# Cross-attention with four heads on 128 rows, 512-column score products, and its LayerNorm inside its own block

### What is the reference?

```python
q = (layernorm(x) @ wq + bq)      # 16 heads of 8, 256 queries a batch item
k = (ctx @ wk + bk)               # ctx: 1601 keys x 96 a batch item
v = (ctx @ wv + bv)
scores = einsum('bhqd,bhkd->bhqk', q, k) / sqrt(8)
out = einsum('bhqk,bhkd->bhqd', softmax(scores), v)
x = x + tanh(g_xattn[0]) * (out @ wo + bo)
...                               # top-2 mixture of experts, a second cross-attention, a two-layer local-attention transformer
```

### Which lines change?

It is all in the cross-attention.

- Tiles: a group's four heads lie on 128 rows of one `k4` tile, 32 rows a head, three terms (high x high, query low, key low) in place of four. `q4` holds each group twice, with the other head of a 64-row half at zero, so that a score product is 64 rows x 512 query columns: two a step, where there were four of 256 columns. Placing a group's keys takes 12 DMAs in place of 16.
- The order of a step beside an `M` unit: maxima product of half 0, scores of half 1, maxima product of half 1, scores of half 0.
- Group 0's keys take 4 products (`G`) in place of 8; group 1's queries (`H`) come by product too.
- LN1's block goes away; its work and the first context turning are units of the stream. `LEAD` goes from 6 to 4, `PLACES` is new, weights for the first products are loaded by ScalarE's queue, the context is read with 12 neighbouring keys a partition.
- The shift's high part is a second reduction and no longer a copy; GpSimd's memsets (now of tiles half the size) are all in one row, early.

```diff
-UNITS_PER_GROUP = QP * TB * (KCH - 1) + 1
-SHIFT_AT, LEAD, VALUES_AFTER = 0.5, 6, 0.6
+STEPS = 2 * TB * (KCH - 1) + 1
+LEAD = 4
+SHIFT_AT, VALUES_AFTER = 0.3, 0.9
-PLACES = {("H", 0): (-2.8, 2.8), ("Q", 0): (0.1,), ("G", 0): (-3.0, -1.5, 1.6, 9.2), ("G", 1): (3.6, 5.6, 7.2, 9.5),
-          ("K", 0): (1.2, 3.2, 4.6, 6.3), ...
-          ("V", 0): (10.3, 11.3, 12.3, 13.6), ("T", 1): (14.3, 14.8, 15.3, 15.8), ("K", 1): (16.2, 16.6, 17.2, 17.6), ...
+PLACES = {("T", 0): (-8.0, -7.9, -7.8, -7.7), ("X", 0): (-7.4, 0.2), ("H", 0): (-6.6, 7.3),
+          ("G", 0): (-7.0, 0.3, 4.6, 6.6), ("Glow", 0): (-6.0, 0.9, 5.3),
+          ("K", 0): (1.1, 2.1, 3.1, 4.1), ("Klow", 0): (1.6, 2.6, 3.6), ("Q", 0): (5.6,),
+          ("V", 0): (8.6, 9.6, 10.6, 11.6), ("T", 1): (19.1, 21.1, 23.1, 25.1),
+          ("K", 1): (28.1, 31.1, 34.1, 37.1), ("Klow", 1): (28.6, 31.6, 34.6), ("V", 1): (44.1, 48.1, 52.1, 56.1)}
...
-        self.k4 = [s.sb(f"k4_{i}", [P, QP, NK], F32R) for i in range(SLOTS)]
-        self.q4 = [s.sb(f"q4_{i}", [P, H1 // 2, S], F32R) for i in range(B)]
+        self.k4 = [s.sb(f"k4_{i}", [P, NK], F32R) for i in range(KEY_TILES)]
+        self.q4 = [s.sb(f"q4_{i}", [P, NQ, 2, S], F32R) for i in range(B)]
...
         def _(pool):
+            ...
+            pool.wait_ge(a.e["rows_done"], DIRECT_KEYS + DIRECT_QUERIES)
+            for i in range(DIRECT_KEYS, KEY_TILES):
+                pool.memset(k4[i][:].bitcast(F32), 1.0).then_inc(a.e["k4_filled"], 1)
+                pool.wait_ge(a.e["k4_filled"], i)
+            pool.memset(q4[0][:, DIRECT_QUERIES:NQ].bitcast(F32), 0.0).then_inc(a.e["q4_zeroed"], 1)
+            ...
...
         def _(pe):
-            pe.wait_ge(a.e["weights_in"], a.WEIGHTS)
+            pe.wait_ge(a.e["made"], 1)
+            a.keep_warm(pe, o_ps, 14)
...
             def tops_and_scores(u, bank, step):
                 tops(u, bank, 0)
                 may_score(step)
-                score(step, 0, 1)
-                score(step, 1, 1)
-                score(step, 0, 0)
+                scores_of(step, 1)
                 tops(u, (bank + 1) % len(side), 1)
-                score(step, 1, 0).then_inc(score_full, 1)
+                scores_of(step, 0).then_inc(score_full, 1)
...
-                        high, low = shift_parts[n % 2][:, :, :, 0, :], shift_parts[n % 2][:, :, :, 1, :]
-                        dve.tensor_copy(high, both).then_inc(shift_split, 1)
+                        dve.tensor_reduce(shift[n % 2][:], maxima[n % 2][:], X, ALU.max, negate=True).then_inc(shift_neg, 1)
+                        dve.tensor_reduce(high, maxima[n % 2][:], X, ALU.max, negate=True).then_inc(shift_split, 1)
...
-            layer_norm(k, "ln1", before=a.first_columns, beside=a.more_columns)
```

More of the change, by code:

```diff
@@ L206 @@
 HI_OF_Q, LO_OF_Q = 0, HD1
[L207 to L208 removed]
+TERMS = 3
+Q_LOW, K_LOW = 1, 2
+SHIFT_ROW = TERMS * HD1
 KCH = -(-NK // BANK)
@@ L341, in keys_placed @@
-    def keys_placed(self, eng, g):
[L343 to L401, removed]
@@ new lines, with place_keys @@
+    BIASES, WEIGHTS = 16 * 2, 16 * 4
+    PLACED_A_GROUP = QP * TERMS
+    def place_keys(self, eng, g, half, part):
+        src = (self.k_hi, self.k_lo)[part][g // NQ]
+        for j in range(2 * half, 2 * half + 2):
+            row = (QH * (g % NQ) + j) * HD1
+            for t in ((K_LOW,) if part else (0, 1)):
+                eng.dma_start(self.k4[g % KEY_TILES][QUAD * j + t * HD1:QUAD * j + (t + 1) * HD1, :].bitcast(F32),
+                              src[row:row + HD1, :].bitcast(F32)).then_inc(self.k4_in[g % KEY_TILES][half], 16)
@@ new lines, in keys_placed, with place_queries @@
+    def keys_placed(self, eng, g):
+        placed = g // KEY_TILES + (g % KEY_TILES >= DIRECT_KEYS)
+        for half in range(2):
+            eng.wait_ge(self.k4_in[g % KEY_TILES][half], 16 * self.PLACED_A_GROUP * placed)
+    def place_queries(self, eng, parts, b, half):
+        first = DIRECT_QUERIES if b == 0 else 0
+        for j in range(2 * half, 2 * half + 2):
+            for t in range(TERMS):
+                src = parts[t == Q_LOW][:, b * S:(b + 1) * S].rearrange("(h j d) n -> j d h n", h=NQ, j=QH)
+                eng.dma_start(self.q4[b][QUAD * j + t * HD1:QUAD * j + (t + 1) * HD1, first:NQ, j % 2, :].bitcast(F32),
+                              src[j, :, first:NQ, :]).then_inc(self.q4_in[b][half], 16)
@@ new lines, with key_rows @@
+    QUERIES_PLACED = 16 * 2 * TERMS
+    def key_rows(self, dve):
+        dve.wait_ge(self.e["rows_zeroed"], 3)
+        dve.wait_ge(self.e["wk_in"], self.FIRST_KEYS)
+        for h in range(DIRECT_KEYS):
+            to = self.wk_rows[:, h, :].rearrange("p (j c) -> p j c", j=QH)
+            src = self.head_columns(self.wk, h).unsqueeze(2).broadcast_to([DC + 1, QH, TERMS, HD1])
+            dve.tensor_copy(to[:, :, 0:TERMS * HD1].rearrange("p j (t d) -> p j t d", d=HD1), src)
+            dve.memset(to[DC:DC + 1, :, SHIFT_ROW:SHIFT_ROW + 2], 1.0).then_inc(self.e["rows_done"], 1)
@@ new lines, in query_rows @@
+    def query_rows(self, dve):
+        dve.wait_ge(self.e["wq_in"], self.FIRST_QUERIES)
+        for h in range(DIRECT_QUERIES):
+            for weight, rows in ((self.wq, self.wq_rows), (self.bq_row, self.bq_rows)):
+                to = rows[:, h, :].rearrange("p (j c) -> p j c", j=QH)
+                src = self.head_columns(weight, h).unsqueeze(2).broadcast_to([weight.shape[0], QH, TERMS, HD1])
+                ins = dve.tensor_copy(to[:, :, 0:TERMS * HD1].rearrange("p j (t d) -> p j t d", d=HD1), src)
+            ins.then_inc(self.e["rows_done"], 1)
@@ L440, in keep_warm, with head_columns @@
+    def head_columns(self, weight, h):
+        return weight[:, QH * HD1 * h:QH * HD1 * (h + 1)].rearrange("p (j d) -> p j d", d=HD1)
     def keep_warm(self, pe, to, times):
         for i in range(times):
-            pe.matmul(to[:, 0:P], self.k.ident[:], self.k.ident[:], start=True, stop=True)
+            pe.matmul(to[:, i % 2 * P:(i % 2 + 1) * P], self.k.ident[:], self.k.ident[:], start=True, stop=True)
     def turn_context(self, pe, to, b, c):
@@ L482, in stage_one @@
         shift = [s.sb(f"shift{i}", [P, TB, QH]) for i in range(2)]
-        shift_parts = [s.sb(f"shift_parts{i}", [P, TB, 2, 2, QP], F32R) for i in range(2)]
+        shift_parts = [s.sb(f"shift_parts{i}", [P, TB, QH, 2], F32R) for i in range(2)]
         shift_rows = [s.sb(f"shift_rows{i}", [2 * QH, S], F32R) for i in range(2)]
@@ L488, in stage_one @@
         o_cols = s.sb("o_cols", [P, S])
-        score_ps = [s.ps(f"score{i}", [P, QH * S]) for i in range(2)]
+        stats = s.sb("stats", [P, NT, 6])
+        mean, half_sum, spread, square, half_var, var, power, rstd = (
+            s.sb(n, [P, NT]) for n in ("mean", "half_sum", "spread", "square", "half_var", "var", "power", "rstd"))
+        xn = s.sb("xn", [P, NT, D])
+        score = [s.ps(f"score{i}", [P, 2 * BANK]) for i in range(2)]
+        side = [s.ps(f"side{i}", [P, BANK]) for i in range(3)]
         o_ps = s.ps("o", [P, BANK])
-        side = [s.ps(f"side{i}", [P, BANK]) for i in range(3)]
         sem = s.sem
-        spare_full, o_cleared, v9_done = sem("spare_full"), sem("o_cleared"), sem("v9_done")
+        spare_full, v9_done = sem("spare_full"), sem("v9_done")
         score_full, probs_done, pv_done = sem("score_full"), sem("probs_done"), sem("pv_done")
@@ L506, in stage_one, with reader @@
         first_tiles = [u[1:] for u in stream if u[0] == "G"]
-        def reader(u, i=0):
+        def reader(u, half=0):
             what, n, c = u
@@ L512, in reader @@
                 return first_k_done, first_tiles.index((n, c)) + 1
-            return {"H": (first_q_done, c + 1), "Q": (q_done, 1),
+            return {"H": (first_q_done, c + 1), "Q": (q_done, 1), "X": (xnT_done, c + 1),
                     "T": (ctxT_done, KCH * n + c + 1), "K": (klo_done, KCH * n + c + 1), "V": (v9_done, KCH * n + c + 1),
-                    "M": (max_done, 2 * (UNITS_PER_GROUP * n + c) + i + 1), "F": (shift_done, n + 1), "N": (o_normed, n + 1),
+                    "M": (max_done, 2 * (STEPS * n + c) + half + 1), "scores": (probs_done, n + 1),
+                    "F": (shift_done, n + 1), "N": (o_normed, n + 1),
                     "W": ((ocols_done, y_done)[c % 2], n + 1)}[what]
         def top_unit(c):
-            return (c // (TB * (KCH - 1)), c % TB, c // TB % (KCH - 1)) if c < UNITS_PER_GROUP - 1 else None
-        banks = side + [score_ps[i][:, j * BANK:(j + 1) * BANK] for i in range(2) for j in range(2)]
-        first_scores = stream.index(("scores", 0, 0))
+            return (c % 2, c // 2 % TB, c // (2 * TB)) if c < STEPS - 1 else None
+        banks = side + [score[i // 2][:, i % 2 * BANK:(i % 2 + 1) * BANK] for i in range(4)]
+        LOWS, WARM = 5, 1
+        first_scores, first_tops = stream.index(("scores", 0, 0)), stream.index(("M", 0, 0))
         def walk():
@@ L538, in walk @@
                 else:
-                    yield u, use, fill % len(side)
```

(167 more changed lines are left out.)

272 lines of the change are left out of this document (112 added, 160 removed).

### Where does the old version spend its time?

The page is one execution under the profiler, slowest core; times in us unless marked ns, Lnnn a source line. Parts: engine busy times, 40 slices in busy tenths (PEclk is TensorE's granted clock), DMA queues, the critical chain, the costliest instruction groups (busy, mean ns, idle before and its releaser), DMA issues. The chain is left out here.

```text
span 506.2 us, 8734 instructions; the slowest of 8 cores (496.5 to 506.2 us)
## 1 busy us (share of the span) xinstructions
PE 418.4 (83%) x3211; PEld 291.3 (58%) x3211; DVE 328.4 (65%) x729; ACT 277.6 (55%) x532; POOL 140.2 (28%) x185
## 2 busy tenths in 40 slices
PE   8895999999899999579989858966359988378986
PEld 7333555554455543358878747954237776246875
DVE  4379678999799940365466565635976535995435
ACT  2362577878677889344343333435456745449543
POOL 3439626524320000140000140005762011780000
PEclk9798899999899999769999977996799999788999
DMA  5322525325212000195000000000000000000000
GB/s 93 91 45 53 87 65 122 78 55 126 61 18 58 2 3 1 51 280 150 24 1 2 0 1 1 2 1 0 0 1 1 1 2 1 0 0 1 2 1 22
DMA packets 20956, 19.02 MB, mean 38 GB/s; under 512 B 13199, under 2 KB 18376, under 8 KB 20914
## 3 DMA queue, kind: packets, MB, share of 16 engines
q1 hardware_dynamic: 17202, 12.06, 9.5%
q0 software_dynamic: 3712, 6.41, 6.1%
HBM read 11.84 MB, written 0.79 MB: 25 GB/s over the span
## 5 line engine op out<-in xcount | busy, mean ns | idle before, releaser
L906 DVE TENSOR_REDUCE a1m_maxima<-a1m_side 128x1 f32<-128x512 f32 (+1 forms) x208 | 126.0, 665 | 19.4 <-PE a1m_side L674 18.9
L848 ACT ACTIVATE a1m_probs<-a1m_score 128x1024 f32<-128x1024 f32 (+1 forms) x104 | 106.3, 1025 | 29.3 <-PE a1m_score L737 28.7
L674 PE MATMUL a1m_side<-a_k,a_q 64*128 64x512 f32 (+1 forms) x256 | 76.0, 419 | 4.0 <-DMA a_k<-a_k_lo 3.5
L737 PE MATMUL a1m_score<-a_q,a_k 64*128 64x256 f32 (+1 forms) x416 | 73.8, 311 | 0.0
L768 PE MATMUL a1m_o<-a1m_probs,a_v 128*9 128x256 f32 (+1 forms) x832 | 65.1, 385 | 2.8 <-ACT a1m_oT L855 1.3
L674 PEld LDWEIGHTS a1m_side<-a_k,a_q 64*128 64x128 f32 x256 | 39.2, 189 | 47.1 <-issue 23.7
L737 PEld LDWEIGHTS a1m_score<-a_q,a_k 64*128 64x128 f32 (+1 forms) x416 | 46.9, 183 | 7.9 <-issue 7.9
L1994 ACT ACTIVATE arena<-tr_score,tr_bias_s,tr_q_factor_s 128x128 f32<-128x128 f32 (+1 forms) x64 | 30.1, 496 | 3.3 <-DVE tr_bias_s L2070 3.2
L338 POOL DMA_DIRECT2D a_k<-a_k_hi x28 | 14.3, 519 | 60.3 <-ACT a1m_shift_rows L823 53.0
L1818 POOL TENSOR_TENSOR tr_part_a_s<-tr_qk_rows_s,t_rot_a 128x512 f32<-128x512 f32 x16 | 23.9, 1518 | 18.5 <-ACT tr_qk_rows_s L1980 15.5
L161 POOL MEMSET ln_power<- 128x4 f32 x4 | 0.4, 104 | 101.4 <-POOLq L91 101.3
(11 more groups left out here) (316 smaller groups left out, 934.0 us busy)
## 6 DMA issues: line engine op xcount, KB each, us to landing
arena<-in_L_ffn_W_dram POOLq DMA_DIRECT2D x16, 128.0 KB, 4.0
t_wqkv<-in_L_ffn_wqkv_dram SPq DMA_DIRECT2D x2, 768.0 KB
a_k<-a_k_hi SPq DMA_DIRECT2D x28, 50.0 KB
a_k<-a_k_hi POOLq DMA_DIRECT2D x28, 50.0 KB, 2.4
a_k<-a_k_lo POOLq DMA_DIRECT2D x28, 50.0 KB, 3.5
a_k<-a_k_lo SPq DMA_DIRECT2D x28, 50.0 KB
m_w<-in_L_ffn_W_dram SPq DMA_DIRECT2D x1, 1364.0 KB, 7.4
a_ctx<-in_ctx_dram SPq DMA_DIRECT2D x2, 576.0 KB
```

Of the source, the lines that this page charges most:

```text
L674: mm = pe.matmul(side[bank][:, j * width:(j + 1) * width], q4[b][rows, h0 // 2 + p, qt * P:(qt + 1) * P], k4[n % SLOTS][rows, p, at:at + w ...
L737: return pe.matmul(score_ps[step % 2][0:n, cols], k4[g % SLOTS][rows, p, t * P:t * P + n], q4[b][rows, h0 // 2 + p, :], start=True, stop=True)
L848: act.activation(probs[step % NPB][0:n, :], score_ps[step % 2][0:n, :], ACT.Exp, scale=float(HD1) ** -0.5).then_inc(probs_done, 1)
L906: dve.tensor_reduce(to, from_, X, ALU.max).then_inc(max_done, 1)
```

### What were the times without the change?

| | |
|---|---|
| device time, median of 3 runs | 515.45 us (514.99 to 522.82) |
| span of the profiled execution, slowest core | 506.2 us (cores 496.5 to 506.2) |
| busy over the span: TensorE matmul / VectorE / ScalarE / GpSimd | 83% / 65% / 55% / 28% |
| granted TensorE clock, mean of the two dies | 0.922 / 0.924 |
| instructions of the profiled core | 8734 |

### What happened to the run time?

New time over old: 1.042, so slower.

The changed kernel takes 536.8 us (median; 530.9 to 564.9) beside 515.2 us before: a ratio of 1.042, 95% interval 1.032 to 1.052. It is slower by 21.6 us by the medians; 494.5 was forecast. Some runs are slower ones, with one die at a lower clock (564.9 us among them): the medians include them and the ratios leave them out, so it is the ratios that compare kernels.

A forecast was written before the change was run, and what follows sets the result against it. The prediction took VectorE's maxima to bound the steady state, leaving gains only ahead of the first exponential: 7 + 4 + 6 + 6 = 23 us, less 1 to 3, so 515.45 - 21 = 494.5 us, range 487 to 504.

The forecast's parts named there:

- a gain of 23 us ahead of the first exponential: Ahead of the first exponential: gains of 7, 4, 6 and 6 us, less 1 to 3 for preparing units beside exponentials.
- Steps 138 to 141 us: Steady state of the cross-attention: the 104 exponentials, 140.7 us before, take 138 to 141, as the 208 reductions stay.
- Wide products bring little in steady state.: Score products in steady state: fewer and wider ones are TensorE work beside VectorE and should bring little.
- The way named for a slower outcome: Steps: 512-column products hold up the other half's maxima product, 0.3 us on each of 104 steps, 31 us; time 526.
- First maximum 6 to 7 us earlier.: Head: without the block change and products waiting for all weights, first maximum at 12 to 13 us, gain 6 to 7.
- Group 0's pass 4 us shorter: Group 0's pass in the head: 20 to 21 us in place of 24.6 with 4 key products, gain 4.
- The 6.26 us cast goes.: After group 0's pass: a reduction in place of the cast, and memsets that end early, give back 6 us.
- The shorter lead gives 6 us.: Before the first exponential: 4 units of lead take about 6 us where 6 units took 12.7, gain 6.

### Why was the prediction wrong?

The forecast was 494.5 us, from a gain of 23 us ahead of the first exponential and steps that stay at 138 to 141 us. The kernel took 536.8 us, 21.6 more than before by the medians (ratio 1.042). Both halves failed: in the mean of the eight cores the stretch from the first to the last exponential took 167.8 us where it had taken 140.3, and the first exponential came 0.6 us earlier (58.5 beside 59.1), not 21.

The main cause is the order of TensorE's in-order stream: the change puts the output copy of a group, the shift's transfer and the key products where TensorE must wait for ScalarE or a DMA, and its clock falls to 1.2 GHz in and behind these waits. With three of these orders put right (a unit of maxima between a key product and the product for its low part; a lead of 6 units; the output copy one step up, with the products with the values) and the new tiles and wide products kept, the kernel was 0.8% slower than before (ratio 1.008, interval 1.004 to 1.013) in place of 4.2%, its median 22.5 us below the changed kernel's. That is four fifths of the loss, and by the end of the stage 22.0 of 27.0 us. What was left of the change gave no gain.

- *"Steps 138 to 141 us, since VectorE holds them and its work is the same."* This step failed. VectorE's work is indeed the same (0.665 us a reduction in both), and an undisturbed step takes 1.22 us in both. But it was read as if nothing else could become the limit: the steps took 167.8 us. All three waits stood in the source. A group's output was copied after the second exponential of the next group, no longer the first: 9.6 us, by the run that moved it back together with the products with the values. The lead of 4 units left the shift's four DMAs on one queue, behind key transfers, too little time: about 5.7 us, by difference. And the second batch item's context, keys and values were prepared between exponentials: 7.8 us of steps, by the run that moved them ahead, for 4.9 us of head.
- *Wide products bring little in steady state.* Right: cut in two again they gave 538.5 us, and steps of 167.5 us. The way named for a slower outcome, wide products that hold up the maxima, was the wrong one, though its 526 lay on the right side.
- *First maximum 6 to 7 us earlier.* 4.4 us on the profiled cores (19.18 to 14.77), 2.0 in the mean of the eight. The term was mis-sized: one core's trace had been taken for all, and that core had the latest first maximum of the eight (the others 15.3 to 18.1 us).
- *Group 0's pass 4 us shorter, with 4 key products in place of 8.* This step failed too, and it used up the gain of the head: the pass became 12.7 us longer, 37.3 in place of 24.6 us. Fewer products were counted, not what lies between them: the low product directly behind its key product made TensorE wait for ScalarE each time, and with the clock at 1.2 GHz the period was 4.36 us, where the two reductions need 1.3. With a unit of maxima in between the period was 2.20 us and the first exponential came 7.3 us earlier. The Trainium skill says in "PSUM — Partial Sum Buffer", section "Engine vs sequencer instructions", that matmuls start and complete in program order. The trace agrees: the maxima product starts at 21.59 us, right behind a low product that waited for ScalarE until 20.90, while VectorE had read the banks by 19.36.
- *The 6.26 us cast goes.* Right: the reduction in its place takes 0.18 us and the subtraction behind it 1.05. In the trace before, the cast (43.82 to 50.08) covers three GpSimd memsets (43.95 to 50.06). The Trainium skill, "SBUF — State Buffer", section "Terms", has VectorE and GpSimd contend for an exclusive port pair; the trace agrees in time, though no run here put the memsets elsewhere by themselves.
- *The shorter lead gives 6 us.* Right at the first exponential (6.3 us from the next group's first maximum, before 12.7), and paid back at later groups, which the sum left out.

The clock took a large part, and the sum had no term for it. TensorE was at 1.2 GHz for 61 us of this stage, before the change for 11.5, with the low products apart 45 and with all three orders put right 32. The Trainium skill, "TensorE: Matmul & The Clock Gate", section "HAM oscillation — how this bites in real kernels", describes such a fall behind waits, there for DMA; the trace agrees in that the low clock went as the waits were taken out. What it costs shows in cores that ran the same order with the clock falling earlier or later: group 0's pass took 30.0 us with 10 us at 1.2 GHz and 35.9 to 38.1 us with 28 to 33, and a key unit 2.82 us at 2.4 GHz and 4.36 at 1.2. By this the clock makes about 9 of the 13.2 us by which that pass grew in the mean. In the steps, a line through the cores of the four kernels whose steps take 167.5 to 168.6 us gives, in most groups, 0.4 us for each us at 1.2 GHz, so that the 24.1 us more of low clock make about 10 of the 27.5 us; both are estimates. The waits are there without it: on cores of these kernels that stayed at 2.4 GHz the last four groups took 19.4, 18.6, 18.1 and 14.4 us, before the change 18.3, 17.2, 16.6 and 13.6. Dummy products that kept the clock at 2.4 GHz in the head left the first exponential at 58.4 us, but they took TensorE's time as well: the first maximum came 2.8 us later, and a key unit took 3.50 us.

Open: with the three orders and the second batch item's places put back, the steps still take 144.8 us (before 140.3), most of it in two groups. The first group took 22.5 us, before 19.9, with 6.5 us at 1.2 GHz. The fourth took 23.0 us, before 20.1; beside it the trace of that kernel has VectorE idle 5.53 us ahead of the first maximum of the sixth group. GpSimd issued that group's keys only behind the expert weights (116.6 to 122.7 us), before the change ahead of them. No run changed this order.

### What carries over to other kernels?

An engine with idle time is not free to be given waits: where one instruction stream feeds two others in order, every unit that needs a copy by another engine wants other work between product and follow-up, and a wait once per group is multiplied by the groups and by the clock that falls behind it. When a diff renames tiles and also moves places in a schedule, price the places first: for each consumer on TensorE, ask what ended its wait before and what ends it now. One core's trace is not the kernel: here cores of one execution differ by up to 8 us in one pass, by when their clock fell. A stage's limit read from the old trace holds only if the order of the waits stays.

### What did the runs show of the hardware?

- The width of the 64-row score products did not matter: two of 512 columns or four of 256 beside the maxima, an undisturbed step takes 1.22 us, and the steps in all 167.8 and 167.5 us.
- The same key unit (a product of 512 columns, a ScalarE copy, the product for the low part) had a period of 4.36 us at 1.2 GHz and 2.82 us at 2.4 GHz, a factor of 1.55 and not 2: ScalarE's copy in it takes 0.69 us in both. With dummy products between them it was 3.50 us at 2.4 GHz.
- Cores with the same instructions differed by up to 8 us in group 0's pass (30.0 to 38.1 us), with 10.0 to 33.0 us of it at 1.2 GHz: 0.34 us for each us at the lower level.
- Dummy products took the time at 1.2 GHz ahead of the first exponential from 35.6 to 0.7 us and moved that exponential by 0.1 us; the stretch from the first maximum to it fell from 43.6 to 40.7 us.
